# Reordering the loads of a fused two-layer decoder: first expert's rows and weights alone ahead of the others, and a fourth row buffer

## The chip, the cores and the metric

The kernel runs on one core of a Trainium2 chip, in one launch. The metric is the device time of that launch in microseconds (us), lower is better. The engines that matter here are PE (the matrix engine), DVE (vector), ACT (scalar) and POOL (GpSimd), which run their own instruction lists side by side and wait for one another through semaphores; SP is a fifth list that only issues transfers. Transfers issued by SP travel in one DMA queue, those of POOL in another; both queues are served by the same 16 DMA engines of the core.

## The reference

Input `x` has 8 sequences of 256 tokens with 256 features; a second input, the context, has the same shape, and a third is a 256 x 256 table of integers. Two decoder layers follow one another; after each sub-layer comes a residual sum and a layer norm.

```
layer 0:  windowed self-attention (16 heads, window 64)
          cross attention with the context (16 heads)
          8 experts, D=256 -> 1024 -> 256, one expert per token (SiLU)
layer 1:  self-attention with rotary positions (2 heads)
          cross attention of the mLSTM kind: scores q.k plus a term q.rpe[hops],
              gates, decay, normaliser; 8 heads
          8 experts 256 -> 128 -> 256, two per token, plus a shared expert (GELU)
```

The term with `rpe[hops]` needs one 256-feature row of a table for each of the pairs of positions; the kernel gathers those rows early, in the background, and writes them in groups to a DRAM buffer called `pos_rows`, from where the second cross attention reads them back.

## The kernel before

`build` (line 2810) runs five stages one after the other, each with its own instruction lists, separated by a barrier of all engines: `layer0_attention`, `moe_experts`, `layer1_attention`, and `cross_attention_and_experts`, which holds the last two sub-layers. The change touches two of them.

**The experts of layer 0** (`moe_experts`, line 1123; about 497 to 693 us). The tokens have been sorted by expert into 23 tiles of 128 rows (`TILES`), in DRAM as `xs_by_expert`. Tile `i` needs the rows `xs` (128 KB), the first weights `w1` (1 MB) and `b1` of its expert, loaded by SP in `load`, and the second weights `w2` (1 MB) and `b2` (a row that is repeated over the partitions, 128 KB in SBUF), loaded by POOL in `second_weights`. There are `RING = 3` buffers of each. PE goes through a software pipeline: `turn(i)` transposes the rows (line 1240), `hidden(i)` is the first product (line 1249, 32 matmul records), `outer(i)` the second (line 1260, 16 records). Its order is turn 0, hidden 0, turn 1, and then for each n: hidden n+1, turn n+2, outer n. `turn` waits for both transfers that raise `s_w1[r]`, the weights and the rows. ACT applies SiLU (line 1290); DVE copies the transposed rows (`turned`, line 1304) and adds `b2` (`finish`, line 1311); POOL stores the tile's result `ys` (`store`, line 1200) and then loads the second weights for tile i+3. SP loads w1 and xs of tile i after hidden(i-3).

Two things that have nothing to do with this sub-layer ride along. `vc` (2112 KB) holds the context values with a column of ones. POOL loads it (line 1210), DVE takes the mean off it in three steps (lines 1321, 1324, 1327), and POOL writes it to DRAM as `centred` (line 1216). And `pool_share` is here `attention.load` (line 79), seven transfers with the constants of the next stage (`cw_...`, 1.5 MB in all).

**The table loop of layer 1's cross attention** (`cross_attention_and_experts`, line 1758; the loop runs from about 833 to 1026 us). It goes over `G = 72` groups of table rows of 512 KB each. For group n, SP loads the rows (`load_rows`, line 1970), PE transposes them (`turn`, line 2192, 8 records), ACT and DVE copy them out (lines 2412 and 2590), PE multiplies them with the queries (line 2210), ACT copies, PE transposes back (line 2221), DVE adds. For the first 16 groups (`HALVES`) PE also computes second scores (line 2180). The rows have a ring of `RING_R = 3` buffers: `load_rows(n)` waits until PE has turned group n-3. Between the row loads SP issues, in fixed places that are counted by `at = n - RING_R`, the other loads of the stage: `gf` and `gi` (gates), six small tables for the experts that come at the end (`s_small`), maxima (`load_max`, 512 KB each), values (`load_values`, 528 KB) and residual rows (`load_x4`, 256 KB). In the last sub-layer, after the loop, buffers 0, 1 and 2 of the ring are used again for other things.

## Time and profile before

| | us |
|---|---|
| median of 3 runs | 1239.12 |
| lowest and highest of them | 1237.22, 1239.94 |
| the profiled execution, its own time | 1240.55 |
| its span | 1238.5 |

| engine | busy us | share of the span |
|---|---|---|
| PE, matmul | 1061.0 | 86% |
| PE, weight load | 827.1 | 67% |
| DVE | 646.0 | 52% |
| POOL | 543.5 | 44% |
| ACT | 512.8 | 41% |

The profile is one execution on the chip. The shares are means over stages that have different limits, so what a change in one stage is worth is read in that stage: which engine stands still there, and for what. The clock of PE that the chip granted is on average 0.92 of the full one; where PE has stood still it is lower for a time. The mean busy share of the 16 DMA engines is given for a stretch together with the bytes that they moved in it, since the one can be full while the other varies.

### The profile page before, as it was taken

The numbers are of one execution on the slowest core, as the hardware profiler recorded it, in microseconds if no ns is written. First come the engines' busy times: TensorE is split into PE (matmuls) and PEld (weight loads), VectorE is DVE, ScalarE is ACT, GpSimd is POOL, SyncE is SP. The second block draws the span as 40 slices with busy tenths as digits, with TensorE's granted clock in tenths as the row PEclk, the third lists the DMA queues.
The fourth block names the chain that finished last, engine by engine and source line by source line (L and its number), as shares of the span: only waits on it lengthen the run. The fifth ranks groups of instructions, "written<-read, shape, count | busy, mean of one in ns | idle before, by whom it ended". The sixth has DMA issues, their size and how long they took to land. (4 is left out here: it accounts for less than half of the span.)

```text
span 1238.5 us, 25828 instructions
## 1 busy us (share of the span) xinstructions
PE 1061.0 (86%) x9778; PEld 827.1 (67%) x9778; DVE 646.0 (52%) x1428; ACT 512.8 (41%) x1005; POOL 543.5 (44%) x662
## 2 busy tenths in 40 slices
PE   6889999999998783399999389979999987888897
PEld 4656666666565452389999367758778865777686
DVE  4245656566565534022111156746547776876666
ACT  1435555546545421123332122344445655543453
POOL 7766767667677771212222277410343234430000
PEclk8989999999999965689999789998989998999999
DMA  5477576674754451899999235225588884210000
GB/s 180 158 270 276 176 274 224 214 287 160 295 172 152 157 171 48 323 311 359 393 334 316 105 96 175 91 95 169 182 300 291 290 270 146 70 36 18 10 18 26
DMA packets 93612, 236.51 MB, mean 191 GB/s; under 512 B 15856, under 2 KB 45376, under 8 KB 87488
## 3 DMA queue, kind: packets, MB, share of 16 engines
q0 software_dynamic: 33104, 116.33, 27.7%
q1 hardware_dynamic: 60400, 118.69, 27.0%
q8 instruction: 74, 1.21, 0.4%
q14 instruction: 34, 0.28, 0.1%
HBM read 165.62 MB, written 69.34 MB: 190 GB/s over the span
## 5 line engine op out<-in xcount | busy, mean ns | idle before, releaser
L1075 POOL DMA_INDIRECT r_buf<-in_rpe,r_cur x288 | 278.3, 966 | 125.5 <-issue 68.8
L779 DVE TENSOR_REDUCE a_nm<-a_sc 128x4 f32<-128x1024 f32 (+2 forms) x106 | 121.7, 1148 | 126.9 <-PE a_sc L500 126.3
L645 ACT ACTIVATE a_pT<-a_tr 128x1024 f32<-128x1024 f32 (+1 forms) x106 | 102.3, 965 | 130.6 <-PE a_tr L502 128.5
L500 PE MATMUL a_sc<-a_km,a_qm 32*128 32x256 f32 (+2 forms) x968 | 120.8, 374 | 3.1 <-ACT a_pT L645 1.6
L502 PE MATMUL a_tr<-a_qm,a_km 32*128 32x256 f32 (+2 forms) x968 | 117.6, 366 | 2.9 <-ACT a_pT L645 2.9
L500 PEld LDWEIGHTS a_sc<-a_km,a_qm 32*128 32x128 f32 x968 | 78.2, 191 | 41.1 <-issue 34.6
L1290 ACT ACTIVATE e_h<-e_ph,e_b 128x128 f32<-128x128 f32 x184 | 52.6, 368 | 116.4 <-PE e_ph L1249 116.4
L1249 PEld LDWEIGHTS e_ph<-e_xsT,e_w 128*128 128x128 f32 x736 | 87.6, 195 | 2.7 <-DVE e_xsT L1304 1.7
L1249 PE MATMUL e_ph<-e_xsT,e_w 128*128 128x128 f32 x736 | 88.0, 279 | 1.0 <-DVE e_xsT L1304 1.0
L2192 PE MATMUL x_banks<-x_ident,x_rows 128*128 128x128 f32 x576 | 78.1, 280 | 11.1 <-DMA x_rows<-pos_rows 11.1
L1260 PE MATMUL e_po<-e_w,e_h 128*128 128x256 f32 x368 | 85.7, 388 | 0.0
L502 PEld LDWEIGHTS a_tr<-a_qm,a_km 32*128 32x128 f32 x968 | 76.6, 188 | 6.2 <-ACT a_pT L645 3.9
L2788 DVE SCALAR_TENSOR_TENSOR x_rT<-x_banks,x_rows,x_rT 128x256 f32<-128x256 f32 x128 | 55.8, 478 | 41.3 <-PE x_banks L2328 40.8
L2192 PEld LDWEIGHTS x_banks<-x_ident,x_rows 128*128 128x128 f32 x576 | 67.1, 146 | 13.8 <-DMA x_rows<-pos_rows 13.4
L1260 PEld LDWEIGHTS e_po<-e_w,e_h 128*128 128x128 f32 x368 | 70.2, 196 | 9.1
L2412 ACT COPY x_rT<-x_banks 128x512 f32<-128x512 f32 x72 | 42.1, 585 | 74.9 <-PE x_banks L2192 74.4
L2312 PE MATMUL x_banks<-x_rT,qblk 128*128 128x256 f32 x256 | 69.3, 394 | 3.7 <-ACT x_rows L2530 3.7
L1200 POOL DMA_DIRECT2D ys<-e_ys x23 | 12.6, 547 | 135.9 <-DVE e_ys L1311 135.9
L2590 DVE COPY x_rT<-x_banks 128x512 f32<-128x512 f32 x72 | 49.3, 687 | 38.0 <-PE x_banks L2192 37.7
L2328 PE MATMUL x_banks<-qblk,x_rows 128*128 128x256 f32 x256 | 66.7, 384 | 0.7 <-DVE x_rT L2788 0.7
L542 PE MATMUL a_op<-a_pT,a_v 128*32 128x256 f32 (+2 forms) x1024 | 62.7, 372 | 3.7 <-ACT a_pT L645 2.8
L1304 DVE COPY e_xsT<-e_pt 128x256 f32<-128x256 f32 x23 | 9.8, 424 | 95.5 <-PE e_pt L1240 95.5
(332 smaller groups left out, 2134.7 us busy)
## 6 DMA issues: line engine op xcount, KB each, us to landing
pos_rows<-r_buf POOLq DMA_DIRECT2D x72, 512.0 KB
x_rows<-pos_rows SPq DMA_DIRECT2D x72, 512.0 KB, 4.5
e_w<-in_w POOLq DMA_DIRECT2D x23, 1024.0 KB, 7.0
e_w<-in_w SPq DMA_DIRECT2D x23, 1024.0 KB, 8.6
xs_by_expert<-a_zeros SPq DMA_DIRECT2D x32, 608.0 KB
r_buf<-in_rpe,r_cur POOLq DMA_INDIRECT x288
work<-centred SPq DMA_DIRECT2D x8, 528.0 KB, 5.1
xq<-runmax SPq DMA_DIRECT2D x8, 512.0 KB, 6.4
```

The source lines that it names most:

```text
L500: last_s = pe.matmul(out, lhsT, rhs, start=(s[0] == L1), stop=True, skip_group_check=True)
L502: last_t = pe.matmul(out, lhsT, rhs, start=(t[0] == L1), stop=True, skip_group_check=True)
L542: ins = pe.matmul(op[r][32 * g:32 * g + 32, ht * S + q0:ht * S + q0 + width], v[layer][:, kt, head_of(ht, g, r), :], buf[:, g % 2, j * wid ...
L645: act.activation(pT[n % 4][:, :, 0:width], bank_of("t", at)[:, :, 0:width], ACT.Exp).then_inc(s_exp, 1)
L779: dve.tensor_reduce(dst, src, AX.X, ALU.max, negate=True).then_inc(s_max, 1)
L1075: pool.indirect_dma_start(out=self.buf[i][:, j, :], out_offset=None, in_=self.dram["rpe"], in_offset=bass.IndirectOffsetOnAxis(ap=self.cur ...
L1249: ins = pe.matmul(ph[p][:, c], w1[r][:, k, c * P:(c + 1) * P], xsT[p][:, k], start=(k == 0), stop=(k == KT - 1), skip_group_check=True)
L1260: ins = pe.matmul(po[p][:], h[p][:, c], w2[r][:, c], start=(c == 0), stop=(c == HT - 1))
L2192: ins = pe.transpose(pt(n % 2, k)[:, u], rows[n % RING_R][:, u, k * P:(k + 1) * P], ident[:])
L2312: ins = pe.matmul(ph[(f * FN + i) % 2], w1s[:, k] if i == 0 else w1[:, k, i - 1], xT[f % 2][:, k], start=(k == 0), stop=(k == KT - 1))
L2328: ins = pe.matmul(fo[(f + i) % 2][:, qt], h[i % 3][:, qt * P:(qt + 1) * P], w2s[:] if i == 0 else w2[:, i - 1], start=(i != 0), stop=True)
L2788: ins = dve.scalar_tensor_tensor(acc[f % 2][:, qt], fo[(f + i) % 2][:, qt], gate[f % 2][:, qt, ORDER[i]:ORDER[i] + 1], acc[f % 2][:, qt], ...
```

## The change

Six edits, in two stages.

In the experts of layer 0:

1. SP issues the rows `xs` of a tile ahead of its weights `w1` (before, it was the other way round). Both still raise the same semaphore.
2. POOL waits until the weights and rows of tile 0 have landed before it issues the second weights of the first three tiles.
3. The load of `vc` moves from the start of the stage to behind the store of tile 0 and the second weights of tile 3; the seven constants of the next stage move behind the second weights of tile 6.
4. DVE's three steps on `vc` each move one tile later.

In the table loop of layer 1:

5. `RING_R` goes from 3 to 4: a fourth buffer of table rows. All other loads keep their place relative to PE's progress, as `at` counts from the ring size, but each row load is issued one group earlier.
6. The six small tables move from ahead of the first load that waits for PE to behind the row load with `at == 11`.

```diff
@@ moe_experts, SP: load @@
                     sp.wait_ge(s_turned, i - 2)
+                sp.dma_start(xs[r][:], xs_rows[bass.ds(row, P), :]).then_inc(s_w1[r], 16)
                 sp.dma_start(w1[r][:], dram["w1"][bass.ds(e, 1)].rearrange("e p k h -> p (e k) h")).then_inc(s_w1[r], 16)
-                sp.dma_start(xs[r][:], xs_rows[bass.ds(row, P), :]).then_inc(s_w1[r], 16)
@@ moe_experts, POOL @@
+            pool.wait_ge(s_w1[0], 32)
             for i in range(RING):
                 second_weights(i, i)
-            pool.dma_start(vc[:], dram["ctx_ones"].rearrange("b p m n -> p b (m n)")).then_inc(s_vc, 16)
-            pool_share(pool)
             for i in range(PASS):
                 store(i, i % 2)
                 second_weights(i + RING, i % RING)
+                if i == 0:
+                    pool.dma_start(vc[:], dram["ctx_ones"].rearrange("b p m n -> p b (m n)")).then_inc(s_vc, 16)
+                if i == 3:
+                    pool_share(pool)
@@ moe_experts, DVE: the three steps on vc, n == 2, 3, 4 -> 3, 4, 5 @@
-                if n == 2:
+                if n == 3:
                     dve.wait_ge(s_vc, 16)
...
@@ cross_attention_and_experts @@
-RING_R = 3
+RING_R = 4
...
-            for tile, source in ((gw[:], dram["gate1"]), (b1[:], dram["f_b1"]), (rscale[:], dram["rscale"]),
-                                 (iota8m, dram["iota8m"]), (w1s[:], dram["f_w1"][:, :, SHARED]),
-                                 (w2s[:], dram["f_w2"][:, SHARED])):
-                sp.dma_start(tile, source).then_inc(s_small, 16)
             for n in range(RING_R, G):
                 load_rows(n)
                 at = n - RING_R
+                if at == 11:
+                    for tile, source in ((gw[:], dram["gate1"]), (b1[:], dram["f_b1"]), (rscale[:], dram["rscale"]),
+                                         (iota8m, dram["iota8m"]), (w1s[:], dram["f_w1"][:, :, SHARED]),
+                                         (w2s[:], dram["f_w2"][:, SHARED])):
+                        sp.dma_start(tile, source).then_inc(s_small, 16)
```

How POOL's list reads at the start of the layer 0 experts. Before: after the second weights of the three first tiles (the last of them heads the piece) come `vc` and the seven constants, and then the store of tile 0.

```order
L1206 DMA e_b<-in_b 128x256
L1210 DMA e_vc<-in_ctx_ones 128x8x528
L79 DMA cw_ident<-in_ident 128x128
L79 DMA cw_w1qkv<-in_w 128x1536
L79 DMA cw_cols<-in_cols 128x10
L79 DMA cw_bv<-in_rows 128x256
L79 DMA cw_rope<-in_rope 128x1024
L79 DMA cw_gw<-in_gw 128x96
L79 DMA cw_gb<-in_gb 16x1
L1200 DMA ys<-e_ys 128x256
```

Now: after the same row comes the store of tile 0, the second weights of tile 3, and then `vc`, ahead of the store of tile 1.

```order
L1206 DMA e_b<-in_b 128x256
L1200 DMA ys<-e_ys 128x256
L1204 TENSOR_LOAD tile_expert
L1204 ISA x2
L1205 ISA
L1205 DMA e_w<-in_w 128x2048
L1206 ISA
L1206 DMA e_b<-in_b 128x256
L1215 DMA e_vc<-in_ctx_ones 128x8x528
L1200 DMA ys<-e_ys 128x256
```

So nine transfers with 3.6 MB leave the start of the stage; `vc` now stands ahead of the second weights of tile 4, the constants ahead of those of tile 7.

How SP's list reads at the start of the table loop. Before: three row loads (one, then two), the gates, the six small tables, and only then the row loads that wait for PE.

```order
L1970 DMA x_rows<-pos_rows 128x1024 x2
L2029 DMA xq<-gate_f 64x256
L2030 DMA xq<-gate_i 64x256
L2034 DMA x_gw<-in_gate 128x256
L2034 DMA x_b<-in_f_b 128x9
L2034 DMA x_rscale<-in_rscale 128x1
L2034 DMA x_iota8m<-in_iota8m 128x16
L2034 DMA x_w1s<-in_f_w 128x2x128
L2034 DMA x_w2s<-in_f_w 128x256
L1970 DMA x_rows<-pos_rows 128x1024 x9
L2040 DMA runmax<-xq 64x256
```

Now: four row loads (one, then three), the gates, and directly the loads that wait for PE; the small tables stand 12 row loads later (nine here, and three more).

```order
L1973 DMA x_rows<-pos_rows 128x1024 x3
L2032 DMA xq<-gate_f 64x256
L2033 DMA xq<-gate_i 64x256
L1973 DMA x_rows<-pos_rows 128x1024 x9
L2044 DMA runmax<-xq 64x256
L1973 DMA x_rows<-pos_rows 128x1024 x3
L2041 DMA x_gw<-in_gate 128x256
```

The store of the running maxima (`runmax`) keeps its distance from PE's progress: it stands behind nine row loads in both.

## Rows read from the trace of the kernel before

**Rows 1.** Waits of PE, 820 to 1110 us: total us, times, longest.
```profile
PE x_banks L2192 <- DMA x_rows<-pos_rows: 11.1, 8, 2.6
```

**Rows 2.** Timeline, first issues of the experts: start us, duration, engine, line, what.
```profile
498.52 0.58 POOL L1205 DMA_DIRECT2D e_w<-in_w  x1 [8.16 <-issue]
...
499.49 0.33 SPq L1178 DMA_DIRECT2D e_xs<-xs_by_expert  x1
...
503.13 0.92 POOL L1210 DMA_DIRECT2D e_vc<-in_ctx_ones  x1
```

**Rows 3.** Timeline of PE in the experts, tiles 0 to 3 and the last.
```profile
511.31 0.66 PE L1240 MATMUL e_pt<-e_ident,e_xs 128*128 128x128 f32 x2 [24.87 <-DMA e_xs<-xs_by_expert]
512.48 5.76 PE L1249 MATMUL e_ph<-e_xsT,e_w 128*128 128x128 f32 x32 [0.52 <-DVE e_xsT L1304]
519.17 0.44 PE L1240 MATMUL e_pt<-e_ident,e_xs 128*128 128x128 f32 x2 [0.92 <-DMA e_xs<-xs_by_expert]
520.12 3.84 PE L1249 MATMUL e_ph<-e_xsT,e_w 128*128 128x128 f32 x32 [0.52 <-DVE e_xsT L1304]
527.71 0.69 PE L1240 MATMUL e_pt<-e_ident,e_xs 128*128 128x128 f32 x2 [3.75 <-DMA e_xs<-xs_by_expert]
528.19 6.30 PE L1260 MATMUL e_po<-e_w,e_h 128*128 128x256 f32 x16
534.32 3.73 PE L1249 MATMUL e_ph<-e_xsT,e_w 128*128 128x128 f32 x32
...
541.57 3.73 PE L1249 MATMUL e_ph<-e_xsT,e_w 128*128 128x128 f32 x32
...
681.28 3.73 PE L1249 MATMUL e_ph<-e_xsT,e_w 128*128 128x128 f32 x32
```

**Rows 4.** Landing times: e_xs from 495, e_w from 530, e_xs from 650, e_vc.
```profile
DMA to landing us min/median/max: 11.7/16.9/22.8
...
DMA to landing us min/median/max: 5.1/5.6/7.4
...
DMA to landing us min/median/max: 13.5/13.7/13.8
...
DMA to landing us min/median/max: 17.9/20.6/23.4
```

**Rows 5.** Windows of the experts: us; PE, PEld, DVE, ACT, POOL; PEclk, DMA share, GB/s.
```profile
535.00:541.00 6.00, 6.00 (x44) 5.66 (x43) 0.42 (x1) 2.29 (x8) 1.64 (x3) 1.00 0.62 207
...
590.00:620.00 30.00, 29.53 (x203) 27.65 (x202) 3.40 (x8) 10.43 (x33) 6.48 (x12) 1.00 1.01 390
...
500.00:677.00 177.00, 158.77 (x1063) 148.04 (x1064) 26.45 (x45) 52.80 (x175) 39.80 (x73) 0.93 0.98 349
```

**Rows 6.** Timeline of SP and PE at the start of the table loop.
```profile
837.44 1.09 PE L2192 MATMUL x_banks<-x_ident,x_rows 128*128 128x128 f32 x8
...
837.92 6.66 SPq L1970 DMA_DIRECT2D x_rows<-pos_rows  x4
...
843.12 1.10 PE L2192 MATMUL x_banks<-x_ident,x_rows 128*128 128x128 f32 x8 [2.32 <-DMA x_rows<-pos_rows]
...
852.54 1.04 PE L2192 MATMUL x_banks<-x_ident,x_rows 128*128 128x128 f32 x8
...
855.69 1.04 PE L2192 MATMUL x_banks<-x_ident,x_rows 128*128 128x128 f32 x8
```

**Rows 7.** Window behind that wait, columns as in rows 5.
```profile
844.00:847.00 3.00, 3.00 (x50) 2.72 (x48) 0.69 (x1) 1.17 (x2) 0.00 (x0) 0.54 0.61 208
```

**Rows 8.** Timeline of PE in the middle of the table loop.
```profile
893.67 1.04 PE L2192 MATMUL x_banks<-x_ident,x_rows 128*128 128x128 f32 x8
...
912.34 1.88 PE L2192 MATMUL x_banks<-x_ident,x_rows 128*128 128x128 f32 x8 [2.40 <-DMA x_rows<-pos_rows]
...
921.68 1.04 PE L2192 MATMUL x_banks<-x_ident,x_rows 128*128 128x128 f32 x8
```

**Rows 9.** Windows there, columns as in rows 5.
```profile
889.00:893.00 4.00, 4.00 (x54) 3.12 (x54) 2.14 (x5) 1.54 (x4) 0.00 (x0) 1.00 0.28 107
...
908.00:912.00 4.00, 1.95 (x26) 1.35 (x26) 1.52 (x4) 1.88 (x3) 2.04 (x2) 1.00 1.02 394
```

More of the change, by code:

```diff
@@ L1318, in _ @@
                 finish(0, n, first=n < 2)
-                if n == 2:
+                if n == 3:
                     dve.wait_ge(s_vc, 16)
                     dve.tensor_reduce(mean[:], values, AX.X, ALU.add).then_inc(s_mean, 1)
-                if n == 3:
+                if n == 4:
                     dve.wait_ge(s_mean, 1)
                     dve.tensor_scalar(mean[:], mean[:], -1.0 / HW, None, ALU.mult).then_inc(s_mean, 1)
-                if n == 4:
+                if n == 5:
                     dve.wait_ge(s_mean, 2)
```

## The prediction

> **What bounds the kernel now.** I read the page's busy shares first: PE 86%, nothing else above 52%. So time comes off only where PE stands still or runs at its low clock. Then the waits of PE in the two stages that the change touches, then the timelines there.
>
> In the table loop PE waits 8 times for table rows, 11.1 us in all, 2.6 at most [rows 1]. In the experts of layer 0 the timeline shows a late start. The first issues are at 498.5 to 499.5 us [rows 2], PE's first work on them at 511.31, and until 534.32 it has done two hidden products, three turns and one outer product, with waits between them that all end with rows or weights landing [rows 3]. From then on a tile takes 541.57 - 534.32 = 7.25 us, and PE hardly waits: hidden product 3 starts at 541.57 and the last one, 22, at 681.28, that is 139.7 us for 19 tiles against 19 x 7.25 = 137.7, so 2.0 us of stalls [rows 3]. What comes after the stage is started by its end, so what the stage gains the kernel gains.
>
> **The change, part by part.**
>
> *Start of the experts.* In the first microseconds seven transfers of 1 MB or more (w1 and w2 of three tiles, and vc) plus the constants share the DMA engines; rows and weights of tile 0 land at 499.49 + 11.7 = 511.2 [rows 2, 4]. Afterwards the SP queue has the engines to itself until tile 0 has landed. The nearest row for one megabyte on a quiet stretch is 5.1 us, the minimum of the second row [rows 4]. w1 now goes out in the slot at 499.49, so it lands at 504.6, and turn 0 starts there instead of at 511.31: 6.7 us sooner. Swapping xs and w1 by itself costs and brings nothing: the semaphore needs both.
>
> Then, at the durations of rows 3: turn 0 to hidden 0 takes 1.17 (505.8), hidden 0 at the low clock 5.76 (511.5), turn 1 to hidden 1 takes 0.95 (512.5), hidden 1 takes 3.84 (516.4), turn 2 to outer 0 takes 0.48 (516.9). Outer 0 took 534.32 - 528.19 = 6.1 us because PE came out of a wait; without the wait it takes a period less a hidden product, 7.25 - 3.73 = 3.5. So hidden 2 starts at 520.4 instead of 534.32: **13.9 us sooner**. Are the loads there? w1 of tiles 1 and 2 go out at 502 and 505 and are needed at 511.5 and 516.4. POOL, released at 504.6, loads an index and issues w2 of tile 0 near 505.5 (I allow 0.9 us), needed at 516.9. Everything for three tiles is 6.8 MB, at the 390 GB/s of rows 5 17.3 us, so about 518; w2 of tile 0 is ahead in its queue and has 11.4 us.
>
> *What moves into the steady part.* vc (2.2 MB) is now issued near 522, ahead of w2 of tile 4 in POOL's queue; the constants (1.6 MB) near 545; the write of centred (2.2 MB) stays where it was relative to PE, one tile later. Extra DMA time at 390 GB/s: 5.5 us and 4.0 us. Deadlines: w2 of tile 4 is issued at 529 and needed by outer 4 at 516.9 + 29 = 546. Behind vc it lands by 522 + 5.5 + two tiles' loads of 6.1 us each (2.4 MB) = 540. DVE's sum over vc moves a tile later and starts at about 543. So these loads fit, each with some 6 us to spare, and POOL's seven extra issues (4.1 us at the 0.58 of rows 2) fit between two of its stores, which are 7.25 us apart.
>
> The unknown is whether the DMA engines can carry the whole stage in less time. Over 500 to 677 us they are busy 0.98 of the time at 349 GB/s [rows 5], and the transfers of the last tiles take 13.7 us to land [rows 4]; the ring allows 2 x 7.25 = 14.5 less the issue. The stretch moves 61.8 MB. To finish in 177 - 13.9 they must do 379 GB/s; the row from 590 to 620 shows 390 at share 1.01, so it is possible but with little to spare. I take 4 us of stalls instead of 2: **experts -11.9**. Bounds: -15.9 if no stall is left; and if the busy share is taken as true work that can't be compressed, only the idle time can go, 0.02 x 177 = 3.5 us, of which 2.3 stands in one place (535 to 541, share 0.62 [rows 5]): -2.5.
>
> Here a rule of the Trainium skill bears on the choice. The row shows share 1.01 at 390 GB/s and share 0.98 at 349 [rows 5]: the same occupancy at different rates. The Trainium skill (Perfetto Trace Analysis, section Identifying the Most-Contended Engine) says that occupancy of the 16 DMA engines misleads and utilization of the memory should be read. By that rule the stage has room and the term is -11.9 or better; by occupancy it is -2.5. The trace agrees with the rule as far as these two rows go.
>
> A second one speaks against the new wait of POOL. POOL's first transfer was issued at 498.52 and now waits 6 us [rows 2]. The Trainium skill (DMA: Bandwidth & Descriptors, section Rules for kernel authors) advises to issue a transfer early and to wait late. By it holding w2 back would cost up to those 6 us at outer 0; by the rows w2 has 11.4 us before PE comes to it, so it costs nothing.
>
> *Start of the table loop.* The row load of group 3 goes out at 837.92 only, behind the six small tables, and PE waits 2.32 us for it; afterwards the granted clock is 0.54 (844 to 847) [rows 6, 7], nearly the lower of its two levels (1.2 of 2.4 GHz). From turn 2 at 837.44 to turn 5 at 852.54 it takes 15.1 us; three groups at the pace behind them, 855.69 - 852.54 = 3.15, are 9.45. Now group 3 is loaded ahead of everything and group 4 right after the gates. Excess 5.65, I take **-5**, as the gates' own chain on DVE and ACT comes closer. Bounds: -2.3 (the wait alone) and -5.7. The six small issues then stand behind the load of group 15, where four buffers cover them.
>
> *Middle of the loop.* From 893.67 to 921.68 there are ten groups; between them PE waits twice for more than 2 us (the longest, 2.6, and 2.40 at 912.34 [rows 1, 8]), each time followed by low clock. Ten groups at 1.9 (the pace of the groups without second scores) are 19 of 28.0 us: excess 9. One more buffer brings each row load 1.9 us forward and past one of the other loads. It doesn't add bandwidth: the DMA engines are full before the second wait (1.02 at 394 GB/s) but nearly idle before the first (0.28 [rows 9]), into which the loads now move. I take **-6**. Bounds: -3 (a bandwidth limit leaves the rest) and -9.
>
> *The other five waits* are 11.1 - 2.3 - 2.6 - 2.4 = 3.8 us [rows 1, 6, 8], most of them under the maxima at the end of the loop. One group's lead of 1.9 us covers most: **-2.7**, between -1 and -4.
>
> *Nothing else:* the fourth buffer is memory only. The small tables are needed at the very end. The end of the loop hands its gain on, since PE, ACT and DVE go straight on from it.
>
> **Sum.** -11.9 - 5 - 6 - 2.7 = -25.6 us, from the profiled execution's own 1240.55: 1215.0. That execution is 1.4 us above the median, so about **1214 us**.
>
> **The rivals.**
>
> *A. The DMA engines are the bound of the experts.* For it: share 0.98, landing times at the ring's limit. Against: the different rates at one share. The experts give -2.5, the loop its -13.7: 1223.
>
> *B. The table loop is short of bandwidth, not of lead.* For it: share 1.02 before the wait at 912. Against: 0.28 just before, and the first wait is an issue made late. The loop gives -6 instead of -13.7, the experts -11.9: 1221.
>
> *C. All stalls go.* -15.9 - 5.7 - 9 - 3.8 = -34: 1205. For it: each wait is short of one period. Against: new chains come up behind.
>
> *D. Slower.* vc took 23.4 us to land when it shared the engines with six large loads [rows 4]. If it, the constants and centred each hold the second weights behind them in POOL's queue past their deadline, PE stalls three times and comes out at the low clock. w2 of tile 4 has 6 us to spare; from 6 us more on it decides. Each stall of 6 us with 3 us of slow clock behind it (5.65 - 2.32 in the loop) makes 27 against the 13.9 won: experts +13. With a loop bound by bandwidth at -6 or less, +7: 1246. Against: w2 of a tile is issued more than two periods ahead.
>
> *E. No change:* the gain of the experts is given back and the loop's waits return elsewhere, for instance at DVE: 1238.
>
> **How the numbers follow.** Forecast 0.50, A 0.17, B 0.14, C 0.11, D 0.04, E 0.04. The range from 1204 to 1229 takes in A, B and C with the ends of their terms (A with the loop at -8 gives 1229). A measurement of this kernel tells about 0.2%, 2.5 us, from no change. Faster by more than that 0.92, within it 0.04, slower 0.04.
>
> **What would show it.** In the experts PE's first turn near 504.6 and hidden 2 near 520.4, no wait before turn 2 or outer 0, the last hidden product 12 us sooner than 681.28, stalls of about 4 us in between, and a mean rate of DMA around 375 GB/s; if the rate stays near 349 at share 1, A is right. In the loop no wait at group 3 and a clock of 1.00 in its first ten groups; from group 19 to 29 about 22 us; waits for rows of 2 to 3 us in total instead of 11.1. A wait of PE for e_w of the second weights around tiles 4, 7 or 9 would show D.

## The result and the profile after

| | before | after |
|---|---|---|
| median, us | 1238.17 (4 runs, 1235.37 to 1239.94) | 1221.49 (4 runs, 1215.21 to 1226.71) |
| ratio, with its 95% interval | | 0.9872 (0.9826 to 0.9918) |
| profiled execution, its own time | 1240.55 | 1215.21 |
| its span | 1238.5 | 1213.7 |

The changed kernel is 17 us faster at the median. The forecast was 1214, the range 1204 to 1229: the sign and the range held, and the time came out 7.5 us above the forecast. The two profiled executions differ by 24.8 us of span, which flatters the change: that of before, at 1240.55 us, is slower than all four of its timed runs, that of after is the fastest of its four. In what follows, one of the ten runs of `experts_only` (1241.36 us) fell in a slower state and is left out of its ratio, though not of its median.

The page of the changed kernel: its span, busy lines, and the slices of PE and of its clock:

```profile
span 1213.7 us, 25808 instructions
...
PE 1047.2 (86%) x9758; PEld 819.7 (68%) x9778; DVE 646.1 (53%) x1428; ACT 513.3 (42%) x1005; POOL 548.8 (45%) x662
...
PE   6889999999998875499999299979999987878897
...
PEclk9989999999999975699999699989999998999999
```

The work of DVE and ACT is what it was, and POOL's is 5 us more (548.8 against 543.5). PE is busy for 1047.2 us instead of 1061.0. Its matmuls are the same, and the trace holds 20 records fewer of some 9770, so most of the difference is less work at the low clock: the mean clock is 0.936 against 0.921.

**The start of the experts.** Timeline of SP, POOL and PE of the changed kernel (start us, duration, engine, line, what; in brackets the idle time before and what ended it), to be read beside [rows 2, 3]:

```profile
492.69 0.33 SPq L1168 DMA_DIRECT2D e_ident<-in_ident  x1
494.61 0.36 SPq L1177 DMA_DIRECT2D e_xs<-xs_by_expert  x1
495.15 0.33 SPq L1178 DMA_DIRECT2D e_w<-in_w  x1
...
500.09 0.66 PE L1243 MATMUL e_pt<-e_ident,e_xs 128*128 128x128 f32 x2 [17.99 <-DMA e_w<-in_w]
...
501.26 5.78 PE L1252 MATMUL e_ph<-e_xsT,e_w 128*128 128x128 f32 x32 [0.52 <-DVE e_xsT L1307]
501.53 0.58 POOL L1205 DMA_DIRECT2D e_w<-in_w  x1 [15.51 <-issue]
...
511.45 0.38 PE L1243 MATMUL e_pt<-e_ident,e_xs 128*128 128x128 f32 x2
511.67 3.62 PE L1263 MATMUL e_po<-e_w,e_h 128*128 128x256 f32 x16
...
515.12 3.73 PE L1252 MATMUL e_ph<-e_xsT,e_w 128*128 128x128 f32 x32
...
518.30 0.92 POOL L1215 DMA_DIRECT2D e_vc<-in_ctx_ones  x1
...
662.52 3.73 PE L1252 MATMUL e_ph<-e_xsT,e_w 128*128 128x128 f32 x32
```

PE starts on the weights of tile 0, 1 MB, 4.9 us after their issue at 495.15; they have landed after 4.8. The waits before turn 2 and outer product 0, which stood in [rows 3], are gone. From SP's first issue at 492.69 to hidden product 2 it takes 22.4 us; before it was 534.32 - 497.03 = 37.3. POOL issues w2 of tile 0 1.4 us after turn 0 could start, and PE doesn't wait for it.

The DMA engines of the changed kernel, windows (us; PE, PEld, DVE, ACT, POOL busy; granted clock, DMA share, GB/s), beside [rows 5]:

```profile
560.00:590.00 30.00, 28.95 (x198) 26.90 (x197) 3.22 (x8) 10.43 (x33) 6.49 (x12) 1.00 1.03 419
590.00:620.00 30.00, 30.00 (x211) 28.32 (x210) 3.82 (x9) 9.15 (x32) 6.48 (x12) 1.00 0.99 354
...
500.00:664.00 164.00, 161.11 (x1100) 151.22 (x1101) 27.29 (x47) 54.17 (x179) 41.75 (x76) 0.98 0.99 375
```

The stage moves its bytes at 375 GB/s, where 379 had been worked out, at a share of 0.99; two stretches of it stand at shares of 1.03 and 0.99 with 419 and 354 GB/s. What made the rates differ at nearly one share, no run here shows.

**The table loop.** PE's waits in it, changed kernel (total us, times, longest); in [rows 1] the first line had 11.1, 8 and 2.6:

```profile
PE x_banks L2196 <- DMA x_rows<-pos_rows: 3.6, 4, 1.3
```

Timeline of PE at its start, turns 2 to 5, where [rows 6] had 15.1 us between the first and the last, and the last turns:

```profile
819.40 1.09 PE L2196 MATMUL x_banks<-x_ident,x_rows 128*128 128x128 f32 x8
822.59 1.04 PE L2196 MATMUL x_banks<-x_ident,x_rows 128*128 128x128 f32 x8
825.74 1.04 PE L2196 MATMUL x_banks<-x_ident,x_rows 128*128 128x128 f32 x8
828.88 1.04 PE L2196 MATMUL x_banks<-x_ident,x_rows 128*128 128x128 f32 x8
...
988.11 0.64 PE L2214 MATMUL x_banks<-x_rT,qblk 128*32 128x128 f32 x16 [0.93 <-ACT x_rT L2416]
...
992.46 0.64 PE L2214 MATMUL x_banks<-x_rT,qblk 128*32 128x128 f32 x16 [2.47 <-issue]
...
993.31 1.76 PE L2196 MATMUL x_banks<-x_ident,x_rows 128*128 128x128 f32 x8
```

Turns 2 to 5 take 9.5 us, at a clock of 1.00 up to turn 10, where [rows 7] had 0.54:

```profile
822.00:845.00 23.00, 23.00 (x432) 20.55 (x429) 17.98 (x38) 14.07 (x25) 4.65 (x5) 1.00 0.54 182
```

All four waits for rows that are left (0.46, 1.03, 0.73 and 1.34 us) stand in the middle of the loop, before turns 21, 22, 25 and 26, at 874 to 888 us. The DMA engines are full there. The window covers groups 19 to 29:

```profile
870.00:893.00 23.00, 19.44 (x314) 15.31 (x313) 13.03 (x26) 11.77 (x23) 12.89 (x10) 1.00 0.99 358
```

In the last rows of the timeline PE waits again, but not for table rows: the product at 992.46 needs the copy of the turned rows that DVE starts at 991.70 only, behind norm steps that take 1.70 and 2.39 us there while POOL works on tiles of 128x1024. At their shortest in the same profile these two steps take 0.69 and 0.68 us:

```profile
985.58 1.70 DVE L2640 TENSOR_TENSOR work<-work,x_lnw 128x512 f32<-128x512 f32 x1
...
988.20 4.20 POOL L2097 TENSOR_TENSOR x_kh<-aT,x_kh 128x1024 f32<-128x1024 f32 x2
...
988.25 2.39 DVE L2647 TENSOR_TENSOR work<-work 128x512 f32<-128x512 f32 x1
...
991.70 0.66 DVE L2594 COPY x_rT<-x_banks 128x512 f32<-128x512 f32 x1
```

### The profile page after: what moved, and what is told of

It is laid out like the page before. It is cut to its first block and busy times, and to the rows that moved or that the text cites. A ratio compares the mean times of both kernels' runs of the same rounds, so it can differ in the third digit from the quotient of the medians.

```text
span 1213.7 us, 25808 instructions
## 1 busy us (share of the span) xinstructions
PE 1047.2 (86%) x9758; PEld 819.7 (68%) x9778; DVE 646.1 (53%) x1428; ACT 513.3 (42%) x1005; POOL 548.8 (45%) x662
## 5 line engine op out<-in xcount | busy, mean ns | idle before, releaser
L1075 POOL DMA_INDIRECT r_buf<-in_rpe,r_cur x288 | 282.3, 980 | 125.5 <-issue 70.3
L500 PE MATMUL a_sc<-a_km,a_qm 32*128 32x256 f32 (+2 forms) x968 | 117.7, 367 | 4.1 <-DVE a_nm L779 4.1
L500 PEld LDWEIGHTS a_sc<-a_km,a_qm 32*128 32x128 f32 x968 | 77.3, 189 | 42.6 <-issue 35.5
L1263 PE MATMUL e_po<-e_w,e_h 128*128 128x256 f32 x368 | 83.1, 379 | 0.6 <-DMA e_b<-in_b 0.6
L1263 PEld LDWEIGHTS e_po<-e_w,e_h 128*128 128x128 f32 x368 | 68.2, 190 | 9.2 <-ACT e_h L1293 0.9
L2097 POOL TENSOR_TENSOR x_kh<-aT,x_kh 128x1024 f32<-128x1024 f32 x16 | 31.4, 1984 | 55.6 <-DMA x_kh<-runmax 55.6
## 6 DMA issues: line engine op xcount, KB each, us to landing
e_w<-in_w SPq DMA_DIRECT2D x23, 1024.0 KB, 11.9
```

Of the source, the lines that this page charges most:

```text
L500: last_s = pe.matmul(out, lhsT, rhs, start=(s[0] == L1), stop=True, skip_group_check=True)
L1075: pool.indirect_dma_start(out=self.buf[i][:, j, :], out_offset=None, in_=self.dram["rpe"], in_offset=bass.IndirectOffsetOnAxis(ap=self.cur ...
L1263: ins = pe.matmul(po[p][:], h[p][:, c], w2[r][:, c], start=(c == 0), stop=(c == HT - 1))
```

## Stage by stage, in all profiles

One pair of profiles doesn't tell the size of a stage's gain here. The table puts together all profiles taken, those of the experiments below too; each column is the difference of two starts on PE in the trace. "To hidden 2" begins at SP's first issue of the experts, the loop is from its first to its last turn, the tail from there to the end of the span.

| kernel | first issue | to hidden 2 | hidden 2 to 22 | to turn 0 | loop | tail | span |
|---|---|---|---|---|---|---|---|
| before | 497.0 | 37.3 | 147.0 | 152.0 | 189.0 | 216.3 | 1238.5 |
| before_again | 487.6 | 36.4 | 145.7 | 151.7 | 186.3 | 219.3 | 1226.9 |
| hold_only | 497.0 | 22.4 | 153.8 | 153.2 | 186.9 | 217.7 | 1230.9 |
| vc_later_only | 496.8 | 29.2 | 148.1 | 152.3 | 185.5 | 219.0 | 1230.9 |
| experts_only | 496.2 | 22.6 | 147.8 | 152.1 | 189.4 | 219.6 | 1227.7 |
| small_later_only | 492.0 | 35.5 | 146.1 | 152.8 | 180.7 | 216.1 | 1223.2 |
| ring4_only | 497.1 | 37.2 | 146.0 | 154.1 | 176.3 | 221.0 | 1231.8 |
| table_only | 495.9 | 35.8 | 146.3 | 153.4 | 179.0 | 220.5 | 1230.9 |
| after | 492.7 | 22.4 | 147.4 | 152.7 | 178.1 | 220.4 | 1213.7 |
| after_again | 495.6 | 22.6 | 147.3 | 152.8 | 176.9 | 221.2 | 1216.4 |
| after_ring3 | 494.8 | 22.5 | 147.4 | 153.6 | 185.8 | 218.3 | 1222.3 |
| gate_first | 497.1 | 23.5 | 148.2 | 151.6 | 177.2 | 217.4 | 1215.0 |
| gate_first_again | 495.0 | 22.5 | 147.6 | 153.3 | 179.2 | 217.7 | 1215.1 |
| gate_first_split | 491.0 | 22.9 | 147.5 | 152.5 | 176.9 | 216.2 | 1207.0 |

The first issue comes behind code that no kernel here touches, and still scatters by 9.5 us. Means further down are over rows of this table, or over the same profiles.

## The experiments

### The change once more: after_again

No edit.

> The changed kernel once more, whole, beside the kernel before on the same chip, to see whether 1221 us, or the 1215 us of its profiled execution, is the value, and whether its last part costs more than before. Theory: experts about 14 us sooner at their last hidden product, table loop about 11 us shorter, the work behind the loop unchanged, so the 4 us that the profiled execution lost there and the 4 us that it won ahead of the experts are chance; median 1215 to 1222. Rival: the part behind the last turn of the table loop is really longer, because the chain of DVE and ACT that the waits for rows used to hide is late there; then a second profile shows again about 220 us from the last turn to the end against 216.

Measured: median 1218.56 us (5 runs, 1216.06 to 1220.92), ratio 0.9854 (0.9819 to 0.9888). Experts and loop repeat within 1.5 us. The tail is again long, 221.2 us after 220.4, against 216.3 in the one profile of before. That speaks for the rival; how much of it is chance, before_again tells.

### The two halves alone: experts_only, table_only

`experts_only` is the kernel before with edits 1 to 4; `table_only` is the kernel before with edits 5 and 6.

> Only the edits of the experts: rows ahead of w1, second weights held until tile 0 is there, vc and the constants later. The table loop is that of the kernel before. By the prediction's sum 11.9 us less than before, by the profile after 14.4 us less (1238 to about 1224). Rival A of the prediction (the DMA engines bound the stage) says 2.5 us less, 1236. If the stages don't add up, because the end of one moves into a slack of the next, it is well below 11.

> Only the edits of the table loop: four row buffers and the small tables later. By the prediction's sum 13.7 us less than before, by the profile after 10.9 us less at the last turn (1227). If the end of the loop doesn't hand its gain on, because DVE and ACT are late there and not the rows, it is some 7 us (1231). Rival B (short of bandwidth) says 6 us less.

Measured: experts_only 1228.71 us (10 runs), ratio 0.9908 (0.9879 to 0.9938), which is 11.4 us of the 1237.5 of before. table_only 1229.46 us (8 runs), ratio 0.9942 (0.9913 to 0.9971), 7.2 us. The two add up to 18.6, and the whole change gave 1 - 0.9854, 18.1 us of the same 1237.5. So nothing speaks against independent halves, as far as these intervals can tell. The plain medians lie closer to before, 8.8 and 8.0 us under it. The experts brought what was forecast (11.9), the loop about half of it (13.7). Both intervals are some 3.5 us wide to either side.

### The parts of the loop: ring4_only, small_later_only, after_ring3

```diff
-RING_R = 3
+RING_R = 4
```

is all of `ring4_only`. `small_later_only` has edit 6 alone, `after_ring3` is the changed kernel with `RING_R = 3`.

> Only the fourth row buffer, with the six small tables where they were, behind the gates. Group 3 is then loaded ahead of the gates and the small tables, but group 4 goes out behind them. Theory that the start of the loop gained by the small tables' move and the rest by the buffer: 5 to 8 us less than before and a wait for rows at turn 4 of up to 2 us. Rival, that the buffer alone does it all and the small tables' move is worth nothing: as much as both table edits together, about 11 us, and no wait at turn 4.

> Only the six small tables moved behind the load of the row group 14, with three row buffers. By the prediction, which read the wait at group 3 as an issue made late behind these six, it gains at least 2.3 us at the start and up to 5. Rival, after the run with the buffer alone had the whole gain of the loop (turn 5 at 13.5 us after turn 0 instead of 19.3, the last turn at 176.3 instead of 189.0): the wait is for the gates' and ring's own order and the small tables are worth little, the start keeps over 17 us to turn 5, the total is within 2 us of before.

> The changed kernel with three row buffers instead of four. Either table edit alone took the loop's start to 13.5 us at turn 5, and the two together did no better, so they are two ways to the same gain there. If the fourth buffer is worth only what it adds in the middle of the loop (turn 30 at 81.7 us after turn 0 instead of 83.4, last turn 176.3 to 179 instead of 180.7), this is 0 to 3 us slower than the changed kernel. By the prediction's terms, in which the middle and the other waits are the buffer's, it is 8.7 us slower.

Measured: ring4_only 1231.93 us (12 runs), ratio 0.9952 (0.9927 to 0.9977). small_later_only 1233.12 (12 runs), ratio 0.9967 (0.9940 to 0.9994). after_ring3 1224.38 (5 runs), ratio 0.9885 (0.9842 to 0.9928). The waits for rows in the loop, of ring4_only and of small_later_only:

```profile
PE x_banks L2192 <- DMA x_rows<-pos_rows: 4.2, 6, 1.3
```

```profile
PE x_banks L2193 <- DMA x_rows<-pos_rows: 8.2, 8, 2.2
```

The theory for ring4_only fell: there is no wait at turn 4, turn 5 comes 13.5 us after turn 0 as in the changed kernel (13.6), and the loop takes 176.3 us. The buffer does it all; beside it, the move of the small tables brings nothing that shows. The rival for small_later_only fell too: without the buffer that move brings turn 5 to 13.5 us as well (14.9 in after_ring3, where PE also waits 1.59 us for group 1), and with three buffers the loop takes 180.7 and 185.8 (after_ring3) instead of a mean of 187.4. So at the start the two edits are two ways to one gain, and the middle is the buffer's. after_ring3 is 3 to 6 us slower than the changed kernel's two medians, which lies between its two expectations; the intervals overlap, so the size is not settled. Its profile shows a loop 8.0 us longer than the mean with four buffers and a tail 2.5 us shorter.

### The kernel before once more: before_again

No edit.

> The kernel before, nothing changed, profiled once more. From the last turn of the table loop to the end its one profile so far takes 216.3 us; four others (both profiles of the changed kernel and those with only a part of the change) take 219.6 to 221.2, and one of these four has the table loop of the kernel before. Theory: the 216.3 is the odd one, a matter of where the stretches of low clock fall, and this profile shows 219 to 221 with the loop at 189 again; then the change costs nothing behind the loop. Rival: the shorter loop really pushes 1 to 4 us behind itself; then this profile shows 216 to 217 again.

Measured: median 1238.79 us (12 runs, 1228.55 to 1243.95), ratio 1.0001 (0.9974 to 1.0029). The profiled run is the fastest of them, 1228.55, though nothing differs: 9.4 us of it are a first issue of the experts at 487.6 instead of 497.0, in front of all that was changed. The tail is 219.3, so 216.3 was indeed low, but over the five profiles with the loop of before the mean is 218.4, and the four with a ring of four and an unchanged tail have 220.8, 220.4 at least. Both readings hold in part: the tail is 2.4 us longer at the mean, and the traces show where. From the last turn to the first matmul behind the gating chain of DVE it takes 17.3 us at the mean of the five and 18.5 at that of the four, as PE waits 6.8 us for the chain in the one and 7.9 in the other. That is half of it.

The other half lies behind. At two token tiles PE waits at the same line for a step of DVE, in most profiles 3.33 us, and the clock over the 3.5 us behind that is 0.51 to 0.66 in these nine profiles. In three of the five profiles one of these two waits is only 2.05 or 2.06 us and the clock stays at 1.00; in none of the four is it so. In before this saves 3.2 us at the fifth token tile, in hold_only and vc_later_only 1.2 us at the fourth. The wait there and the window around it, in before, before_again and after:

```profile
1139.17 1.08 PE L2347 MATMUL x_banks<-x_kh,work 128*32 128x128 f32 x32 [2.06 <-DVE work L2633]
...
1136.00:1147.00 11.00, 8.95 (x156) 7.84 (x155) 6.32 (x19) 2.53 (x6) 0.00 (x0) 1.00 0.01 1
```

```profile
1125.94 1.93 PE L2347 MATMUL x_banks<-x_kh,work 128*32 128x128 f32 x32 [3.33 <-DVE work L2633]
...
1125.00:1129.50 4.50, 3.56 (x72) 3.59 (x76) 2.15 (x6) 0.00 (x0) 0.00 (x0) 0.62 0.01 4
```

```profile
1112.73 1.80 PE L2351 MATMUL x_banks<-x_kh,work 128*32 128x128 f32 x32 [3.33 <-DVE work L2637]
...
1112.50:1116.50 4.00, 3.77 (x77) 3.80 (x81) 1.44 (x5) 0.22 (x1) 0.00 (x0) 0.57 0.02 4
```

Whether the change has a part in this second half, or it is chance, four and five profiles don't settle. The shorter loop alone is not the cause of the longer tail: small_later_only has a loop 6.7 us shorter than the mean of before, three buffers, and the shortest tail of the table, 216.1. The four long tails all have the fourth buffer.

A second thing stands in this profile. At the start of the loop PE waits 1.53 us for group 3 (2.32 in [rows 6]), and this time the clock stays at 1.00 over what follows, where [rows 7] has 0.54:

```profile
830.40 1.09 PE L2192 MATMUL x_banks<-x_ident,x_rows 128*128 128x128 f32 x8 [1.53 <-DMA x_rows<-pos_rows]
...
820.00:840.00 20.00, 17.76 (x338) 15.71 (x339) 12.83 (x25) 12.08 (x22) 0.00 (x0) 1.00 0.65 218
```

Turn 5 then comes 15.4 us after turn 0 instead of 19.3. Over the five profiles with the loop of before it is 15.4 twice and 19.1 to 19.3 three times, and the two groups differ in the wait itself: 1.51 and 1.53 us in the two (vc_later_only, before_again), with a clock of 1.00 over the 5 us behind it, and 2.18, 2.23 and 2.32 us in the three (experts_only, hold_only, before), with 0.61 to 0.64.

### The parts of the experts: hold_only, vc_later_only

```diff
+            pool.wait_ge(s_w1[0], 32)
             for i in range(RING):
                 second_weights(i, i)
```

is all of `hold_only`. `vc_later_only` has the moves of `vc` and of the seven constants (eight transfers), and of DVE's steps, without this wait and without the swap of `xs` and `w1`.

> Of the experts' edits only the wait of POOL: second weights held until tile 0 has landed, with vc and the constants still right behind the second weights of tile 2. Theory that the lead comes from tile 0 having the DMA engines to itself: turn 0 some 7 us sooner, but hidden product 2 less than 14 us sooner, because vc and the constants (3.8 MB) now compete with rows and weights of tiles 1 to 3; 5 to 10 us less than before in all. Rival, that vc and the constants don't matter: as much as with all edits of the experts, 11 to 14 us.

> Of the experts' edits only the later place of vc and of the constants; POOL doesn't wait. Second weights of three tiles then share the DMA engines with rows and weights of three tiles from the start. Theory: turn 0 comes little sooner (0 to 4 us), since 6.8 MB still go out in the first microseconds, but outer 0 and hidden 2 find everything there by 518 to 520; the stage gains 5 to 12 us and catches up with the full edits by hidden product 2 or 3. Rival, that the lone transfer of tile 0 is what pays: under 4 us.

Measured: hold_only 1233.38 us (12 runs), ratio 0.9966 (0.9941 to 0.9991). vc_later_only 1234.21 (12 runs), ratio 0.9983 (0.9957 to 1.0009). From the table: to the last hidden product the stage takes 182.6 us without an edit (mean of five), 176.2 with the wait alone, 177.3 with the moves alone, and 170.3 with all (mean of seven). Gains of 6.4 and 5.3 add up to 11.7 of 12.3. The 0.6 left, within which the swap of `xs` and `w1` must lie, is less than these rows scatter; the swap was not run by itself. The ratios are weaker witnesses: 4.2 us for the wait, and 2.1 us for the moves, whose interval reaches past no change; so the moves alone are shown to gain by the stage's own rows, not by the total.

The two work in different places. With the wait alone PE is at hidden product 2 after 22.4 us, as with all edits: the theory had expected less there. But then vc, issued at 510.24 ahead of w2 of tile 3, and the constants are in the way. Timeline of hold_only:

```profile
510.24 0.92 POOL L1211 DMA_DIRECT2D e_vc<-in_ctx_ones  x1
...
521.48 0.53 POOL L1205 DMA_DIRECT2D e_w<-in_w  x1 [0.60 <-issue]
...
538.61 0.38 PE L1241 MATMUL e_pt<-e_ident,e_xs 128*128 128x128 f32 x2
544.34 5.16 PE L1261 MATMUL e_po<-e_w,e_h 128*128 128x256 f32 x16 [5.35 <-DMA e_b<-in_b]
```

```profile
523.00:544.00 21.00, 15.26 (x103) 13.90 (x102) 5.87 (x5) 5.72 (x20) 3.23 (x6) 1.00 1.03 409
544.00:551.00 7.00, 6.66 (x31) 5.90 (x32) 1.04 (x4) 0.00 (x0) 0.54 (x1) 0.76 1.01 417
```

The second weights of tile 3 need 21.4 us from issue to landing with the engines full, and `b2` behind them lands last, 22.1 us after its own issue. PE waits 5.35 us and works on at 0.76 of its clock. That is rival D's mechanism, with one stall instead of three, and it costs 153.8 - 147.6 = 6.2 us against the mean of the kernels with all edits. With the moves alone it doesn't arise, turn 0 is where it was (14.1 us after the first issue against 14.3), and 29.2 us are needed to hidden product 2.

### What follows the loop: gate_first, gate_first_again, gate_first_split

```diff
             for i in range(2):
                 pool.memset(gate[i], 0.0).then_inc(s_zero, 1)
-            args(10)
             token_bias(0)
+            pool.wait_ge(s_gate, 1)
+            args(10)
             args(11)
```

on the changed kernel. `args(u)` prepares on POOL the arguments of the decay for a later step, with operations on tiles of 128x1024; `token_bias` adds a bias to residual rows; `s_gate` says that DVE has written the first gates, at the end of its gating chain, a row of small steps that PE waits for. `gate_first_split` also puts `args(9)` behind the two memsets.

> The changed kernel, and behind the table loop POOL does token_bias(0) first and then waits until the first gates are written before it goes on with args(10) and args(11); args(9) stays where it is, under the last turns. In both kernels the first gating chain of DVE takes 9 us, with small operations of 0.17 us that take 0.8 to 1.6 us while POOL works on tiles of 128x1024, and PE waits 6.7 to 8.9 us for it and comes out at the low clock. Theory that POOL slows them: the chain takes 4 to 5 us, PE's wait falls to 2 to 4 us, from the last turn to the end some 216 us instead of 220.8, the median 4 to 6 us under the changed kernel's (1213 to 1216). Rival, that the chain is slow by itself or that args(10) and args(11) are then late for the heads of the second token tile: PE waits there instead and the median stays within 2 us of 1219.

> As the kernel with the gates first, and args(9) moved behind the last turn too. Theory that args(8) and args(9) are what slows DVE and holds PE in the last three turns of the table loop (9.0 and 8.0 us for them in the two profiles of the changed kernel against 7.4 in the best run): args(9) under the end costs nothing there, the last three turns take 6 to 7 us, and the median falls by 1 to 2 us below the kernel with only the gates first. Rival, that the end of the loop waits for the chain of DVE and ACT anyway: no difference, or args(9) now stands in the gating chain's time and costs 1 us.

> The kernel with the first gates ahead of args(10) and args(11) once more, to see whether its 1213.6 us against 1218.6 and 1221.5 of the changed kernel stands: the intervals of the ratios to the kernel before nearly touch (0.9745 to 0.9828 against 0.9819 to 0.9888). Theory: PE waits 2 to 3 us for the first gates instead of 7 to 8, median 1211 to 1216. Rival, that the difference was the scatter of a few runs: 1217 to 1221.

Measured: gate_first 1213.56 us (6 runs), ratio 0.9786 (0.9745 to 0.9828); again 1214.96 (6 runs), ratio 0.9811 (0.9776 to 0.9845). gate_first_split 1216.72 (7 runs), ratio 0.9832 (0.9794 to 0.9869). DVE's first gating chain in the changed kernel, its first, third and last step and what POOL does meanwhile, and PE behind it:

```profile
1001.86 3.75 POOL L2097 TENSOR_TENSOR x_kh<-aT,x_kh 128x1024 f32<-128x1024 f32 x2
...
1002.18 1.60 DVE L2736 TENSOR_SCALAR x_s<-x_e 128x16 f32<-128x16 f32 x1 [2.89 <-ACT x_e L2506]
...
1004.11 1.53 DVE L2738 TENSOR_SCALAR x_s<-x_s,x_rscale 128x16 f32<-128x16 f32 x1
...
1011.33 0.17 DVE L2751 TENSOR_TENSOR x_rows<-x_s,x_m 128x16 f32<-128x16 f32 x1
...
1011.56 0.69 PE L2302 MATMUL x_banks<-x_ident,x_rows 128*128 128x128 f32 x2 [7.35 <-DVE x_rows L2751]
```

and the same in gate_first:

```profile
1005.35 0.17 DVE L2737 TENSOR_SCALAR x_s<-x_e 128x16 f32<-128x16 f32 x1 [2.88 <-ACT x_e L2507]
...
1005.84 0.23 DVE L2739 TENSOR_SCALAR x_s<-x_s,x_rscale 128x16 f32<-128x16 f32 x1
...
1008.94 0.18 DVE L2752 TENSOR_TENSOR x_rows<-x_s,x_m 128x16 f32<-128x16 f32 x1
1009.17 0.69 PE L2303 MATMUL x_banks<-x_ident,x_rows 128*128 128x128 f32 x2 [1.34 <-DVE x_rows L2752]
1009.19 3.75 POOL L2097 TENSOR_TENSOR x_kh<-aT,x_kh 128x1024 f32<-128x1024 f32 x2 [4.51 <-DVE x_rows L2752]
```

With POOL at rest the chain takes 3.8 us instead of 9.3, PE waits 1.34 us instead of 7.35, and the tail is 217.4 and 217.7 us instead of 220.8 at the mean. That POOL's work slows the chain can also be read inside the changed kernel: all five of its steps that take 1.00 us or more overlap an operation of POOL, and between 1008.14 and 1009.39, where POOL is at rest, seven steps take 0.17 or 0.18 each. The chain is as slow in the kernel before (9.2 us), where PE waits nearly as long:

```profile
1039.26 0.69 PE L2298 MATMUL x_banks<-x_ident,x_rows 128*128 128x128 f32 x2 [6.67 <-DVE x_rows L2747]
```

The theory holds, and the medians of this version, 1213.6 and 1215.0, lie under the 1221.5 and 1218.6 of the changed kernel by 4 to 8 us, though the intervals of the ratios overlap at their ends. The profiles show 3.2 us of that, in the tail. Of the 6 us that PE's first wait lost, some goes to the second gating, where POOL now works and PE waits 2.5 us instead of 1.7. The theory of the split one didn't show at the end of the loop: the last three turns take 7.8 us, against 7.2 in gate_first (10.3 in its repeat) and 9.0 and 7.9 in the changed kernel. Its tail of 216.2 is the shortest of the three, but its median is no better, so nothing is claimed for it.

## Why the prediction was right or wrong

**The start of the experts: right, nearly to the number.** Hidden product 2 was to come 13.9 us sooner. In the pair it came 37.3 - 22.4 = 14.9 sooner relative to SP's first issue, over all profiles 36.4 - 22.7 = 13.7. The landing at 504.6 was worked out on the clock of the profiled execution; counted from the first issue that is 7.6 us, and 7.4 was measured. Outer product 0, 3.5 us from its start to that of hidden product 2, took 515.12 - 511.67 = 3.45. One small miss in it, that POOL needed 1.4 us to its first issue instead of 0.9, cost nothing, as nobody waited for it. What the term did not say is how the edits share it. To hidden product 2 the wait of POOL alone brings all of it (22.4 us) and the moves alone half (29.2). But the wait alone then gives 6.2 us back at tile 3, which the moves prevent, so that over the whole stage the two gain about the same.

**The steady part: right.** Two more microseconds of stalls were allowed, 147.6 - 146.2 = 1.4 came. The experts' term was -11.9 and is 13.7 - 1.4 = 12.3 by the profiles and 11.4 by experts_only's ratio. Rival A fell: the stage moved its bytes at 375 GB/s with the share at 0.99 instead of 0.98. The Trainium skill (Perfetto Trace Analysis, section Identifying the Most-Contended Engine) says that occupancy of the 16 DMA engines misleads; the rows agree, with shares of 1.03 and 0.99 at 419 and 354 GB/s. That the stage had room did not follow from this rule, though: the prediction worked out no utilization of the memory, and read the room off the 390 GB/s of another stretch.

**The hold on POOL's loads.** hold_only delays POOL's first transfer on purpose and still reaches hidden product 2 14.0 us sooner than the kernels without an edit (36.4 - 22.4). The Trainium skill (DMA: Bandwidth & Descriptors, section Rules for kernel authors) advises to issue a transfer early and to wait late; here the measurement decides against it for w2. With vc and the constants already out of the way, w2 issued early (vc_later_only) has PE at hidden product 2 after 29.2 us, and w2 held back after 22.7. The explanation fits the rows: PE starts on tile 0 4.9 us after the last of its two loads is issued (495.15 to 500.09) when w2 and vc are held, and 11.8 us after it (499.49 to 511.31 [rows 2, 3]) when they are not.

**The table loop: the step that was mis-sized.** The terms were -5, -6 and -2.7, in all -13.7. The profiled pair shows 189.0 - 178.1 = 10.9, and over all profiles the loop fell from 187.4 (five) to 177.8 (six with the ring of four; gate_first_split is left out, as it moves work under the loop's end): -9.6.

| | forecast | profiled pair | means |
|---|---|---|---|
| to turn 5 | -5 | -5.6 | 17.7 to 13.8, -3.9 |
| turn 5 to 30 | -6 | -4.8 | 71.5 to 68.2, -3.3 |
| turn 30 to the last | -2.7 | -0.6 | 98.3 to 95.8, -2.5 |

At the start the mechanism was right: no wait at group 3, and a clock of 1.00 up to turn 10. The size was that of one execution. The excess of 5.65 us was 2.32 of wait and 3.3 behind it, and in two of five profiles PE waited only 1.5 us there and nothing was lost behind. The execution on which the sum rests had the longer wait, and the longest loop but one of the five.

In the middle the term of -6 was too large even in the pair. The ten groups for which 22 us were expected take 23.3, and every wait for rows that is left, 3.6 us in all, stands there with the DMA engines at a share of 0.99. The row loads issued from 865 to 890 us take 7.5 us to land at the median, those of the whole loop 4.6. This fits the bandwidth limit which the prediction had as the bound of this term, at -3; no run here takes that limit away to show it.

**"Nothing else", and "the end of the loop hands its gain on": this failed.** The tail was put at 0 and is 2.4 us longer at the mean. The waits for rows at the loop's end had run beside POOL's work for the maxima and DVE's norm steps. With the rows in time, PE meets DVE there: issue, ACT and DVE end its waits now, and in the pair only 0.6 us are left of the 2.8 us of waits for rows that are gone. Right behind it the first gating chain stands under the same work of POOL. 1.2 of the 2.4 us lie ahead of the end of that chain. gate_first shows what POOL's work on it costs, a wait of 7.35 us that is 1.34 without it; but the chain is slow in the kernel before as well, where PE waited 6.7 us for it, so of this wait only the 1.1 us between the means can belong to the change. The other 1.2 us are stretches of low clock further on; whether they came with the change stays open.

**The sum.** -12.3 for the experts, -9.6 for the loop, +2.4 for the tail and +0.7 between experts and loop (152.3 to 153.0, within that column's scatter) make -18.8; measured were -16.7 and -18.9 at the medians of the two comparisons. The forecast terms make -25.6. Of the 6.8 us between, 4.1 are the loop's size, 2.4 the tail and 0.7 the part between; the experts gave 0.4 more than their term.

**The rivals.** B had given 1221 by a loop worth 6 us for want of bandwidth. That the time came out so near is in part luck. B fits the middle of the loop, where the waits that are left stand with full DMA engines. It is not right for the start and the end, where the waits for rows went, and the loop gave 9.6 us and not 6; the tail, which B left alone, made up for it. C, all stalls gone, did not come. D did not come either, but hold_only shows that its mechanism is real, and that edit 3 keeps it away. E is excluded by the interval.

## What to carry to other kernels

A wait at the start of a stage that stands with everything issued at once is worth ordering by deadline: give the first consumer's loads the queues alone, and place the large ones that nobody awaits behind the loads that come due next. Each of the two alone gave about half of the gain here, and together they gave the sum.

Before a term is read off one profiled execution, look at the same wait in a second one. Here it was 2.2 to 2.3 us in three and 1.5 in two, and with the low clock that came behind the longer one only, the two kinds lie 3.8 us apart. This kernel's executions scatter by 15 us with nothing changed, and stages that no edit touches by 9.5.

When an early wait is removed, look at what ran beside it on the other engines. Here the next gain, 4 to 8 us by the medians and 3.2 by the profiles, was to let POOL rest while DVE runs a chain of 19 small steps that PE waits for.

## What the runs showed of the hardware

A DVE step of 0.17 us on 128x16 took 1.60 us while POOL ran a 128x1024 operation, though the two share no data, and the whole chain 9.3 us instead of 3.8. Steps that ran while POOL was at rest kept 0.17 us. Not every step that overlapped an operation of POOL was slowed: the reciprocal of the chain took 0.25 us both times.

Behind PE's wait for group 3 the low clock went with the longer wait, in all five profiles with the loop of before: after 2.18, 2.23 and 2.32 us it was 0.61 to 0.64 over the next 5 us, after 1.51 and 1.53 us it stayed at 1.00. The wait is not all that decides. At two places in the tail, over all fourteen profiles, the clock stayed at 1.00 after each of the five waits of 2.04 to 2.06 us; after waits of 3.33 us it was 0.50 to 0.69 over the next 3.5 us in 22 cases, and stayed at 1.00 in one (gate_first_split).

The sixteen DMA engines at a share of 1.0 carried between 354 and 419 GB/s in one stage. Why the rates differed, no run here shows.
